# One full-width reciprocal a round on VectorE, and a multiplication on GpSimd that puts in the zeros of the other head

## The chip, the cores and the metric

The kernel runs on one core of a Trainium2 chip. The metric is the time of one execution on the device in microseconds; the median of several runs counts.

## What is computed

A cross-attention block and a mixture of experts over 8 batches of 512 tokens with 256 features. The attention has 16 heads of 16 features, a causal mask, and a softmax that runs over the queries, not over the keys: each key has one maximum and one sum.

```python
score = jnp.einsum('bhqd,bhkd->bhqk', qh, kh) / jnp.sqrt(jnp.float32(nd))
score = jnp.where(causal, score, -jnp.inf)
attn = jax.nn.softmax(score, axis=-2)
out = jnp.einsum('bhqk,bhkd->bhqd', attn, vh)
...
x = x + jnp.tanh(g_xattn[0]) * _L0_xattn_ref(_layernorm(x, axis=-1), ctx_1024, ctx_1024, ...)
x = x + jnp.tanh(g_ffn[0]) * _L0_ffn_ref(_layernorm(x, axis=-1), L0_ffn_gate_w, L0_ffn_expert_w)
```

The second part sends each token to the one of 8 experts with the highest score. Since the softmax normalises each key over the queries, the kernel does not divide the probabilities: it multiplies the rows of V by one over the key's sum.

## The kernel before, in words

Each engine has its instructions written out in order, with semaphores between them. A batch is worked off in ten rounds: two halves of the heads (`KD`), five rounds each (`ROUNDS`). A round takes one or two blocks of 64 keys, and for each of four pairs of heads (`PAIRS`, index `g`) the 128 partitions of a tile hold 64 keys of one head of the pair and 64 keys of the other. So a round has 4 or 8 tiles.

For a tile, TensorE computes the scores (L807) and adds the mask (L823), into one of six PSUM banks; VectorE takes the negated maximum of each partition (`maxes`, L1334); ScalarE takes the exponential into `probs` and its sum into `z_sum` (L1087). A bank is used again when its exponentials are done. When the four pairs of a round have their sums, VectorE inverts them (`invert_z`, L1338 to 1344). GpSimd multiplies V's rows by the result (`scale_v`, L586, one instruction of 128x128 for each block), and TensorE multiplies `v_scaled` with `probs` (L844) and adds up in `attn_ps`.

The two heads of a tile share the product: `v_scaled` has, for each pair, 32 columns, 16 for each head (`s`), and the part of the other head must be zero in each partition. That is what `z_inv` is for: its last axis is `s`, it is zeroed once (L1206), and each reciprocal writes only the half of the partitions and the `s` that belong together:

```python
for head in range(2):
    at = slice(64 * head, 64 * (head + 1))
    last = nc.vector.reciprocal(z_inv[at, slots, :, head], z_sum[at, slots, :])
last.then_inc(zinv_done, len(BLOCKS_OF[rnd]))
```

VectorE's order is written out in `iteration`: in round `rnd` the maxima of pair 0 and pair 1, then `invert_z` of the round before (in front of pair 2), then the maxima of pairs 2 and 3. Between them stand other pieces, by round: copies out of PSUM (`xhatT`, `ctxT`, `v_rows`), the statistics of x two batches ahead (L1350 to L1366), and for the batch before the residual sum (`add_y`, L1235), its statistics (L1253 to L1267) and the routing (L1272 to L1327).

GpSimd's order: in round `rnd` the scaling of the round before, and then by round the layernorm steps of two batches ahead (L521, L532, L543), the power for 1/sqrt (L560), the additions of a bias to `x_ring` (L554), and in round 9 four scatters of the routed rows to DRAM (L570). The scaling of round 9 stands behind those scatters.

TensorE's order interleaves with the scores and L844 the projections of the next batch (L703, L722), the transposes (L660) and the output projection, gate and ranks of the batch before (L735 to L774). These use one PSUM bank, `misc_ps`, in turn, with ScalarE (`stage_proj`, L1070) or VectorE emptying it.

Batch 0 stands apart, batches 1 to 5 are a hardware loop, 6 and 7 stand apart; in 7 the expert weights are transposed and combined (L790, L1410) in the place of the next batch's work. Behind the last batch comes the ending: output projection, routing, and 39 tiles of 128 rows through their experts (L1012, L1025, L1601), stored by GpSimd (L640).

## Time and profile before

| | |
|---|---|
| median of 3 runs | 488.03 us (487.15 to 488.52) |
| the profiled execution | 489.99 us |
| its span | 488.2 us |
| busy: TensorE, VectorE, ScalarE, GpSimd | 409.9, 350.4, 337.7, 195.2 us |
| mean granted clock of TensorE | 0.944 |

The profile shows one execution; the median is of other ones. "Busy" is the time in which an engine works on at least one instruction; the names in the rows are PE (TensorE), PEld (its weight loads), DVE (VectorE), ACT (ScalarE), POOL (GpSimd). In the timeline, neighbours of one line are merged, with their count behind an x, and idle time in front of a group stands in brackets, with what ended it. A start plus a duration can lie behind the start of the next row: then the two instructions overlapped.

### The profile page before, as it was taken

To read this page: it belongs to the slowest core of one execution; us is meant where nothing else is said; L and a number is where in the kernel's file an instruction comes from. 1 tells how busy PE (TensorE), PEld (TensorE's weight loads), DVE (VectorE), ACT (ScalarE), POOL (GpSimd) and SP (SyncE) were. 2 spreads that over 40 slices of the span, in tenths; PEclk is the share of its full clock that TensorE was granted. 3 is DMA by queue.
4 is the path that set the end of the run, shared out by engine and by line. 5 is a ranking of instruction groups with operands and counts; after the bars stand their busy time and mean duration, and the time that the engine had idled before them with its cause. 6 is when DMAs were issued, how large, how long until landed. Compare 5 with 4: busy or idle time off the path is not lost.

```text
span 488.2 us, 13142 instructions
## 1 busy us (share of the span) xinstructions
PE 409.9 (84%) x4094; PEld 238.0 (49%) x4094; DVE 350.4 (72%) x1113; ACT 337.7 (69%) x1174; POOL 195.2 (40%) x339
## 2 busy tenths in 40 slices
PE   5808899999899889988998899899988974888980
PEld 2504445455455544554554455455645541676860
DVE  5135857789798979897979788878988897362330
ACT  2204859888787879787878787887878694465730
POOL 5032334042623460545245434531161125167773
PEclk9965889999999999999999999999998996799995
DMA  6280112113121220223121311020111001377721
GB/s 205 44 289 13 45 21 70 44 44 88 26 64 48 81 59 28 59 70 87 43 47 39 87 43 43 3 83 0 43 49 40 1 2 44 104 229 222 226 92 34
DMA packets 43470, 34.90 MB, mean 71 GB/s; under 512 B 22022, under 2 KB 39567, under 8 KB 43440
## 3 DMA queue, kind: packets, MB, share of 16 engines
q1 hardware_dynamic: 39408, 25.41, 19.6%
q0 software_dynamic: 3456, 8.60, 4.9%
q10 hardware_dynamic: 576, 0.53, 0.3%
q8 instruction: 14, 0.23, 0.2%
q14 instruction: 16, 0.13, 0.1%
HBM read 17.00 MB, written 10.57 MB: 56 GB/s over the span
## 4 chain that ended last, share of the span: by engine, by line
issue 28%; PE 26%; DVE 24%; POOL 9%; ACT 7%; DMA 2%; SPq 2%; DVEq 0%; POOLq 0%; ACTq 0%
DVE neg_max L1334 15%; PE scores_ps L807 7%; PE misc_ps L703 5%; ACT probs L1087 5%; PE scores_ps L1025 3%; PE attn_ps L1025 3%; PE attn_ps L844 2%; POOL regions L570 2%; POOL v_scaled L586 2%; DVE z_inv L1343 2%; POOL out_x L640 2%; DVE v_rows L1223 1%; PE scores_ps L735 1%; PE misc_ps L660 1%; POOL x_ring L554 1%
## 5 line engine op out<-in xcount | busy, mean ns | idle before, releaser
L1087 ACT ACTIVATE probs<-scores_ps,neg_max 128x192 f32<-128x192 f32 (+7 forms) x512 | 251.8, 507 | 80.4 <-DVE neg_max L1334 76.8
L1334 DVE TENSOR_REDUCE neg_max<-scores_ps 128x1 f32<-128x192 f32 (+7 forms) x512 | 209.1, 448 | 49.2 <-PE scores_ps L823 46.6
L586 POOL TENSOR_TENSOR v_scaled<-v_rows,z_inv 128x128 f32<-128x128 f32 x128 | 49.5, 402 | 225.8 <-DVE z_inv L1343 225.3
L807 PE MATMUL scores_ps<-queriesT,keys 32*128 32x384 f32 (+7 forms) x1024 | 109.7, 453 | 12.7 <-ACT probs L1087 11.6
L1087 ACT ACTIVATION_READ_ACCUMULATOR probs<-scores_ps,neg_max 128x1 f32 x512 | 107.4, 210 | 0.0
L844 PE MATMUL attn_ps<-probs,v_scaled 128*32 128x512 f32 (+7 forms) x1024 | 81.7, 427 | 5.2 <-POOL v_scaled L586 5.2
L807 PEld LDWEIGHTS scores_ps<-queriesT,keys 32*128 32x128 f32 x1024 | 50.2, 187 | 57.4 <-ACT probs L1087 49.8
L640 POOL DMA_INDIRECT out_x<-probs x39 | 38.1, 976 | 13.6 <-issue 9.8
L703 PE MATMUL misc_ps<-xhatT,wq 128*128 128x512 f32 x56 | 29.2, 646 | 7.8 <-ACT stage L1070 7.4
L570 POOL DMA_INDIRECT regions<-x_rows,dest x32 | 31.5, 983 | 10.3 <-issue 10.3
L823 PEld LDWEIGHTS scores_ps<-causal_bf,mask_rows 32*128 32x128 bf16 x640 | 23.8, 94 | 24.0 <-issue 13.3
L1343 DVE RECIPROCAL z_inv<-z_sum 64x8 f32<-64x8 f32 (+1 forms) x160 | 28.9, 181 | 4.2 <-ACT probs L1087 2.9
L1145 ACT ACTIVATE h_rows<-probs 128x256 f32<-128x256 f32 x39 | 23.4, 603 | 11.8 <-DMA probs<-regions 11.8
L722 PE MATMUL misc_ps<-wv,ctxT 128*64 128x128 f32 x480 | 29.5, 276 | 2.4 <-DVE logitsT L1272 2.4
L722 PEld LDWEIGHTS misc_ps<-wv,ctxT 128*64 128x64 f32 x480 | 26.0, 137 | 10.3 <-DVE ranked L1283 5.0
L844 PEld LDWEIGHTS attn_ps<-probs,v_scaled 128*32 128x32 f32 x1024 | 22.5, 111 | 16.5 <-POOL v_scaled L586 6.6
L823 PE MATMUL scores_ps<-causal_bf,mask_rows 32*128 32x128 bf16 (+1 forms) x640 | 29.6, 206 | 0.0
L703 PE MATMUL misc_ps<-ctxT,wk 128*128 128x512 f32 x56 | 29.6, 653 | 0.0
L735 PE MATMUL misc_ps<-wo,attnT 128*128 128x256 f32 x112 | 27.9, 392 | 0.0
L735 PEld LDWEIGHTS misc_ps<-wo,attnT 128*128 128x128 f32 x112 | 20.1, 189 | 14.0 <-DVE ctxT L1387 9.4
L1350 DVE BATCH_NORM_STATS2 stats<-x_ring 128x6 f32 (+1 forms) x32 | 13.0, 421 | 16.3 <-DMA x_ring<-in_x 15.9
L1025 PE MATMUL scores_ps<-expertT,hT 128*128 x80 | 21.6, 392 | 2.3 <-ACT hT L1060 2.0
(174 smaller groups left out, 473.7 us busy)
## 6 DMA issues: line engine op xcount, KB each, us to landing
probs<-regions SPq DMA_DIRECT2D x39, 130.0 KB, 2.5
ctx_in<-in_ctx SPq DMA_DIRECT2D x8, 512.0 KB, 3.4
x_ring<-in_x SPq DMA_DIRECT2D x8, 512.0 KB, 4.3
keys<-stage SPq DMA_DIRECT2D x128, 32.0 KB, 2.1
queriesT<-stage SPq DMA_DIRECT2D x14, 256.0 KB, 2.4
expert_rows<-in_L_ffn_expert_w SPq DMA_DIRECT2D x1, 2048.0 KB, 11.4
out_x<-probs POOLq DMA_INDIRECT x39, 2.6
regions<-padding ACTq DMA_DIRECT2D x4, 130.0 KB
```

The lines of the kernel that those rows point to most:

```text
L570: nc.gpsimd.indirect_dma_start(regions[:, :], bass.IndirectOffsetOnAxis(ap=dest[:, t:t + 1], axis=0), x1_rows[:, t, :], None)\
L586: nc.gpsimd.tensor_tensor(v_scaled[:, slot].rearrange("p g (s d) -> p g s d", s=2), rows.rearrange("p a (g d) -> p (a g) d", d=HD).unsquee ...
L640: nc.gpsimd.indirect_dma_start(out_rows, bass.IndirectOffsetOnAxis(ap=rows_in[:, s, ID:ID + 1].bitcast(U32), axis=0), rows_in[:, s, 0:D], ...
L703: last = nc.tensor.matmul(bank("proj", j, c), w[:, k, P * m:P * (m + 1)], src[:, k, :], start=(k == 0), stop=(k == KD - 1))
L722: last = nc.tensor.matmul(bank("v", i, c)[64 * head:64 * (head + 1), P * kb:P * (kb + 1)], ctxT[:, k, keys], wv[:, k, :].rearrange("p (g s ...
L735: last = nc.tensor.matmul(bank("y", i, c)[:, D * t:D * (t + 1)], attnT[:, h, cols], wo[:, h, :], start=(h == 0), stop=(h == KD - 1))
L807: product = nc.tensor.matmul(score_columns(tiles[g] + m, queries(kb)), keys[h][rows, kb].rearrange("p s k -> p (s k)"), queriesT[h][rows, ...
L823: masked = nc.tensor.matmul(to, mask_rows[rows, c, :, :].rearrange("p s k -> p (s k)"), mask, start=False, stop=(c == 1))
L844: last = nc.tensor.matmul(attn_ps[32 * g:32 * (g + 1), KB * kb:T], v_scaled[:, slot, g, :], probs[:, slot, g, 0:queries(kb)], start=(kb == ...
L1025: last = nc.tensor.matmul(expert_banks[k % 2], hT[:, k % HT_SLOTS, half, :], expertT[:, half, bass.ds(e, 1), :].rearrange("p a f -> p (a f)"),
L1087: nc.scalar.activation(probs[:, slot, g, 0:L], score_columns(n, L), ACT.Exp, bias=neg_max[:, slot, g:g + 1], accum_out=z_sum[:, slot, g:g ...
L1334: nc.vector.tensor_reduce(neg_max[:, blk % RING, g:g + 1], score_columns(n, queries(KEY_BLOCKS[blk % NKB])), AX_X, ALU.max, negate=True).t ...
```

## The change

Three things. `z_inv` loses its last axis: VectorE computes one reciprocal a round over all 128 partitions. A constant, `head_half`, is one where partition and head belong together and zero elsewhere; four memsets make it in place of the one that zeroed `z_inv`. And GpSimd multiplies the reciprocals by it, into a new tile `z_parted` (`part_z`), waits for its own result, and scales V's rows by that as before. The semaphore `zinv_done` now counts rounds, and only `part_z` waits for it.

```diff
--- before.py
+++ after.py
@@ -140,7 +140,8 @@
         probs = sb("probs", [P, RING, PAIRS, T])
         neg_max = sb("neg_max", [P, RING, PAIRS])
         z_sum = sb("z_sum", [P, RING, PAIRS])
-        z_inv = sb("z_inv", [P, RING, PAIRS, 2])
+        z_inv = sb("z_inv", [P, RING, PAIRS])
+        z_parted = sb("z_parted", [P, RING, PAIRS, 2])
         attnT = sb("attnT", [P, KD, T])
         wq = sb("wq", [P, KD, D])
         wk = sb("wk", [P, KD, D])
@@ -156,6 +157,7 @@
         identity = sb("identity", [P, P])
         causal_bf = sb("causal_bf", [P, 2, KB], BF16)
         mask_rows = sb("mask_rows", [P, 2, 2, KB], BF16)
+        head_half = sb("head_half", [P, 2])
         minus_half = sb("minus_half", [P, TT])
         stats = sb("stats", [P, TT, 6])
         mean_var = sb("mean_var", [P, TT, 2])
@@ -265,6 +267,7 @@
         max_done = sem("max_done")
         exp_done = sem("exp_done")
         zinv_done = sem("zinv_done")
+        z_parted_done = sem("z_parted_done")
         v_scaled_done = sem("v_scaled_done")
         pv_done = sem("pv_done")
         attn_copied = [sem(f"attn_copied{h}") for h in range(KD)]
@@ -572,9 +575,19 @@
                     x1_rows[:, t, :], None)\
                     .then_inc(last_stored if isinstance(c, int) and c == B - 1 else regions_stored, 16)
 
+            def part_z(b, rnd):
+
+                n = len(BLOCKS_OF[rnd])
+                slots = slice(BLOCKS_OF[rnd][0] % RING, BLOCKS_OF[rnd][-1] % RING + 1)
+                pool.wait_ge(zinv_done, BATCH_ROUNDS * b + rnd + 1)
+                nc.gpsimd.tensor_tensor(
+                    z_parted[:, slots, :, :].rearrange("p r g s -> p (r g) s"),
+                    head_half[:].unsqueeze(1).to_broadcast([P, PAIRS * n, 2]),
+                    z_inv[:, slots, :].rearrange("p r g -> p (r g)").unsqueeze(2)
+                    .to_broadcast([P, PAIRS * n, 2]), ALU.mult).then_inc(z_parted_done, 1)
+
             def scale_v(b, blk):
 
-                pool.wait_ge(zinv_done, BLOCKS * b + blk + 1)
                 if not (isinstance(b, int) and BLOCKS * b + blk < RING):
                     pool.wait_ge(pv_done, BLOCKS * b + blk - RING + 1)
                 if blk == 0:
@@ -587,10 +600,12 @@
                     v_scaled[:, slot].rearrange("p g (s d) -> p g s d", s=2),
                     rows.rearrange("p a (g d) -> p (a g) d", d=HD).unsqueeze(2)
                     .to_broadcast([P, PAIRS, 2, HD]),
-                    z_inv[:, slot].unsqueeze(3).to_broadcast([P, PAIRS, 2, HD]),
+                    z_parted[:, slot].unsqueeze(3).to_broadcast([P, PAIRS, 2, HD]),
                     ALU.mult).then_inc(v_scaled_done, 1)
 
             def scale_round(b, rnd):
+                part_z(b, rnd)
+                pool.wait_ge(z_parted_done, BATCH_ROUNDS * b + rnd + 1)
                 for blk in BLOCKS_OF[rnd]:
                     scale_v(b, blk)
 
@@ -1203,7 +1218,9 @@
 
             def choose_heads():
 
-                nc.vector.memset(z_inv[:], 0.0)
+                for head in range(2):
+                    nc.vector.memset(head_half[64 * head:64 * (head + 1), head:head + 1], 1.0)
+                    nc.vector.memset(head_half[64 * head:64 * (head + 1), 1 - head:2 - head], 0.0)
                 dve.wait_ge(wv_loaded, 32)
                 for head in range(2):
                     at = slice(64 * head, 64 * (head + 1))
@@ -1338,10 +1355,7 @@
             def invert_z(b, rnd):
                 slots = slice(BLOCKS_OF[rnd][0] % RING, BLOCKS_OF[rnd][-1] % RING + 1)
                 dve.wait_ge(exp_done, TILES * b + UNIT_LAST[rnd, PAIRS - 1] + 1)
-                for head in range(2):
-                    at = slice(64 * head, 64 * (head + 1))
-                    last = nc.vector.reciprocal(z_inv[at, slots, :, head], z_sum[at, slots, :])
-                last.then_inc(zinv_done, len(BLOCKS_OF[rnd]))
+                nc.vector.reciprocal(z_inv[:, slots, :], z_sum[:, slots, :]).then_inc(zinv_done, 1)
 
             def x_stats_of(c, t):
                 if t == 0:
```

On VectorE, here is round 7 of the loop's body, from the product in front of the reciprocals (L1288, in the changed file L1305) to the next maxima behind them. Before:

```order
L1288 TENSOR_TENSOR ranked<-ranked,first_wins 128x32 [waits logits_read]
L1340 REGISTER_ALU
L1343 RECIPROCAL z_inv<-z_sum 64x8 [waits exp_done]
L1343 RECIPROCAL z_inv<-z_sum 64x8
L1334 TENSOR_REDUCE neg_max<-scores_ps 128x1 [waits scores_done2]
L1334 TENSOR_REDUCE neg_max<-scores_ps 128x1
L1241 REGISTER_ALU
L1293 TENSOR_REDUCE top_rank<-ranked 128x4 [waits route]
```

With the change (L1334 is now L1351, L1343 is L1358, L1293 is L1310):

```order
L1305 TENSOR_TENSOR ranked<-ranked,first_wins 128x32 [waits logits_read]
L1357 REGISTER_ALU
L1358 RECIPROCAL z_inv<-z_sum 128x8 [waits exp_done]
L1351 TENSOR_REDUCE neg_max<-scores_ps 128x1 [waits scores_done2]
L1351 TENSOR_REDUCE neg_max<-scores_ps 128x1
L1258 REGISTER_ALU
L1310 TENSOR_REDUCE top_rank<-ranked 128x4 [waits route]
```

One instruction of 64x8 is gone; nothing else has moved.

On GpSimd, the scaling behind round 7's wait in the loop, with what follows it. Before:

```order
L577 REGISTER_ALU
L586 ISA [waits pv_done,zinv_done]
L586 TENSOR_TENSOR v_scaled<-v_rows,z_inv 128x128
L577 REGISTER_ALU
L586 ISA [waits pv_done,zinv_done]
L586 TENSOR_TENSOR v_scaled<-v_rows,z_inv 128x128
L560 TENSOR_TENSOR x_rows<-x_eps,minus_half 128x4 [waits x1_var_eps]
L554 ISA [waits xhat_ready,wo_scaled]
```

With the change (`part_z` is L583, the scaling L599, the power L563):

```order
L582 REGISTER_ALU
L583 TENSOR_TENSOR z_parted<-head_half,z_inv 128x16 [waits zinv_done]
L592 REGISTER_ALU [waits z_parted_done]
L599 ISA [waits pv_done]
L599 TENSOR_TENSOR v_scaled<-v_rows,z_parted 128x128
L592 REGISTER_ALU
L599 ISA [waits pv_done]
L599 TENSOR_TENSOR v_scaled<-v_rows,z_parted 128x128
L563 TENSOR_TENSOR x_rows<-x_eps,minus_half 128x4 [waits x1_var_eps]
L557 ISA [waits xhat_ready,wo_scaled]
```

The product comes ahead of the two scalings and takes over their wait for `zinv_done`; the first scaling waits for the product, with its register and address instructions behind that wait.

## Rows read from the trace of the kernel before

**Rows 1.** The page: busy time by engine, TensorE's clock in 40 slices, chain by line.

```profile
PE 409.9 (84%) x4094; PEld 238.0 (49%) x4094; DVE 350.4 (72%) x1113; ACT 337.7 (69%) x1174; POOL 195.2 (40%) x339
...
PEclk9965889999999999999999999999998996799995
...
DVE neg_max L1334 15%; PE scores_ps L807 7%; PE misc_ps L703 5%; ACT probs L1087 5%; PE scores_ps L1025 3%; PE attn_ps L1025 3%; PE attn_ps L844 2%; POOL regions L570 2%; POOL v_scaled L586 2%; DVE z_inv L1343 2%; POOL out_x L640 2%; DVE v_rows L1223 1%; PE scores_ps L735 1%; PE misc_ps L660 1%; POOL x_ring L554 1%
```

**Rows 2.** Windows: stretch, busy us of PE, PEld, DVE, ACT, POOL, clock, DMA, GB/s.

```profile
143.60:189.90 46.30, 42.39 (x482) 23.47 (x478) 39.38 (x127) 37.61 (x139) 19.44 (x34) 1.00 0.20 57
```

**Rows 3.** Waits, 236.2 to 282.5: engine, what, releaser: us in total, times, longest.

```profile
POOL v_scaled L586 <- DVE z_inv L1343: 25.4, 9, 4.7
```

**Rows 4.** Chain in order of time, one batch: start us, us, what.

```profile
213.78 0.10 DVE z_inv L1343
...
213.90 0.20 DVE z_inv L1343
```

**Rows 5.** Timeline, VectorE, one round: start us, us, what [idle before <-releaser].

```profile
259.90 0.18 DVE L1288 TENSOR_TENSOR ranked<-ranked,first_wins 128x32 f32<-128x32 f32 x1
260.00 0.40 DVE L1343 RECIPROCAL z_inv<-z_sum 64x8 f32<-64x8 f32 x2
260.43 0.76 DVE L1334 TENSOR_REDUCE neg_max<-scores_ps 128x1 f32<-128x128 f32 x2
261.21 0.19 DVE L1293 TENSOR_REDUCE top_rank<-ranked 128x4 f32<-128x32 f32 x1
```

**Rows 6.** Instructions of L1343: ns least, median, most; starts; forms.

```profile
L1343 DVE RECIPROCAL z_inv<-z_sum x160: 135/183/202, 45.6 to 408.6; 64x8 f32<-64x8 f32 x96, 64x4 f32<-64x4 f32 x64
```

**Rows 7.** Timeline, GpSimd: a small instruction of the set-up, the power.

```profile
4.18 0.20 POOL L497 IOTA region_base<- 128x8 f32 x1
...
261.29 1.01 POOL L560 TENSOR_TENSOR x_rows<-x_eps,minus_half 128x4 f32<-128x4 f32 x1
```

**Rows 8.** Timeline: two scalings on GpSimd, and TensorE's use of the second.

```profile
260.58 0.76 POOL L586 TENSOR_TENSOR v_scaled<-v_rows,z_inv 128x128 f32<-128x128 f32 x2 [2.95 <-DVE z_inv L1343]
...
275.23 0.40 POOL L586 TENSOR_TENSOR v_scaled<-v_rows,z_inv 128x128 f32<-128x128 f32 x1
...
276.34 0.64 PE L844 MATMUL attn_ps<-probs,v_scaled 128*32 128x256 f32 x8
```

**Rows 9.** Timeline: VectorE beside GpSimd's additions in the loop, and in the ending.

```profile
262.58 0.47 DVE L1297 TENSOR_TENSOR onehot<-ranked,top_rank 128x32 bf16<-128x32 f32 x1
...
265.91 1.42 POOL L554 TENSOR_TENSOR x_ring<-x_ring,bo_all 128x256 f32 x2
265.93 0.73 DVE L1322 TENSOR_TENSOR seen<-seen,batch_seen 128x8 bf16<-128x8 bf16 x1
...
431.20 0.15 DVE L1322 TENSOR_TENSOR seen<-seen,batch_seen 128x8 bf16<-128x8 bf16 x1
```

**Rows 10.** Timeline, TensorE: where it waits in a batch.

```profile
239.90 0.66 PE L660 MATMUL misc_ps<-identity,ctx_in 128*128 128x128 f32 x4 [0.29 <-DVE x_rows L1235]
...
258.39 0.33 PE L760 MATMUL misc_ps<-identity,logitsT 128*128 128x128 f32 x1 [0.48 <-DVE v_rows L1223]
...
263.15 0.18 PE L768 MATMUL misc_ps<-onehot,earlier_bf 128*128 128x32 bf16 x1 [0.35 <-issue]
...
269.17 1.95 PE L703 MATMUL misc_ps<-xhatT,wq 128*128 128x512 f32 x4 [1.14 <-ACT stage L1070]
...
279.96 1.13 PE L807 MATMUL scores_ps<-queriesT,keys 32*128 32x128 f32 x10 [0.52 <-ACT probs L1087]
...
315.49 1.96 PE L703 MATMUL misc_ps<-xhatT,wq 128*128 128x512 f32 x4 [1.14 <-ACT stage L1070]
```

**Rows 11.** Timeline, ScalarE: last group of round 8.

```profile
267.43 0.42 ACT L1087 ACTIVATE probs<-scores_ps,neg_max 128x192 f32<-128x192 f32 x1 [0.58 <-DVE neg_max L1334]
```

**Rows 12.** Timeline, the end of the last batch.

```profile
412.70 0.42 POOL L586 TENSOR_TENSOR v_scaled<-v_rows,z_inv 128x128 f32<-128x128 f32 x1
...
413.18 1.08 PE L844 MATMUL attn_ps<-probs,v_scaled 128*32 128x256 f32 x8 [3.88 <-POOL v_scaled L586]
```

## The prediction

> **What bounds the kernel now.** I read the page first. TensorE is busy 84% of the span, VectorE 72%, ScalarE 69%, GpSimd 40%; its chain by lines says that the row maxima of VectorE (L1334) carry more of the path than any other line, and it names `z_inv` as well [rows 1]. So the bound is no single engine: it changes hands inside each batch. The windows view shows how regular this is: the five batches of the hardware loop pass alike, 46.3 us each (the Q1 projection starts at 269.17 and again at 315.49 [rows 10]), with 42.4 us of TensorE, 39.4 of VectorE and 37.6 of ScalarE in it [rows 2]. TensorE is idle for only 3.9 us of a batch, so no shortening of another engine can give more than that per batch.
>
> The waits view says that GpSimd sits idle for 25.4 us of such a batch, waiting for `z_inv` [rows 3]. Then the chain of waits, in order of time: in one batch it runs through six of the ten pairs of reciprocals, each time through the end of the first and the whole of the second; one pair stands in [rows 4]. I name a pair by the round whose maxima stand around it; it inverts the sums of the round before. Rounds 0, 2, 3, 6, 7 and 8 have theirs on the chain, the other four where another engine sets the pace.
>
> Then VectorE's timeline around such a pair [rows 5]. The reader should lay end against start. The multiplication of L1288 runs from 259.90 for 0.18 us, to 260.08, and the first reciprocal starts at 260.00: neighbours overlap by 0.08. The pair ends at 260.40 and the next maximum starts only at 260.43; the pair of maxima ends at 261.19 and L1293, the next reader of SBUF, starts only at 261.21. So around a reciprocal that starts at partition 64 VectorE loses its overlap three times: in front of the second reciprocal, behind it, and in front of the next instruction that reads SBUF.
>
> **The change, part by part.**
>
> *VectorE.* Of 160 reciprocals [rows 6] 80 go. A pair takes 0.40 us for 8 columns [rows 5]. The one that stays reads 128 partitions and as many columns; I give it the 0.18 to 0.20 us of one of now, since length here follows columns. The second, with its gap, is 0.21 us. If the lost overlaps (0.10 each: the 0.08 and the gap of 0.02 to 0.03) come back behind it, a round gives another 0.20, so 0.41 us; that is 4 us of VectorE in a batch. The bounds are 0.21 and 0.41; I take the upper one, as rows 5 show the gap only behind the half-width pair and an overlap elsewhere. The Trainium skill, "VectorE: DVE Perf Modes", section "Two Vector instructions with no wait between them", states a model that fits: an instruction whose first input from a memory, or output, starts in another 32-partition group than the last one waits until all earlier ones are done. Without that rule the 0.21 alone would be the sum.
>
> *GpSimd.* Each of 80 rounds gets one multiplication of 128x8 or 128x16, and the wait for its own result. The trace has no small product of this kind. Nearest rows: an IOTA of 128x8 0.20 us, the scaling of 128x128 about 0.36 to 0.40, and the power of 128x4 1.01 [rows 7, 8]. I take 0.15 to 0.2: the operation is the scaling's, on an eighth of its elements, and a power is another function. A semaphore costs GpSimd about 0.18 us (pair done 260.40, scaling starts 260.58 [rows 5, 8]); the first product has no address instruction behind its wait, the scaling still has. So `v_scaled` starts some 0.25 to 0.35 us later behind the reciprocal than now, which itself ends 0.2 earlier: about 0.1 net. Ends kept for the range: 0.2 and 1.2 us.
>
> What covers that: TensorE reads `v_scaled` 0.7 us after it is ready in the tightest round (275.63 against 276.34 [rows 8]; GpSimd comes there straight from four scatters, so two additions count), about 1.0 or more in the others. Behind the product in GpSimd's queue stand the scaling, the layernorm steps, `x_ring` and the scatters; all but the scaling have microseconds of room, except at the end (below). No DMA changes; SP's queue is untouched.
>
> *The shared path of the two engines.* L1322 takes 0.73 us beside a GpSimd addition (265.93, ends with that addition's first half), and 0.15 in the ending, where none runs; L1297 takes 0.47 beside another addition [rows 9]. Both are on the chain. With GpSimd 0.3 later behind the reciprocal, L1322, asked for 0.7 us behind the reciprocal's end, meets a scaling that is about to finish, no longer the addition: 0.4 to 0.5 us given back. L1297 meets the end of the power in place of the addition's middle: somewhere between 0.3 gained and 0.3 lost, which I put at nothing.
>
> *What a loop batch gains.* A gain of VectorE counts only where TensorE waits for it. Starting at L703 (269.17):
> - round 0: its reciprocal and one lost overlap behind the statistics give 0.4; TensorE waits 0.52 at 279.96 for exponentials that follow [rows 10]. Take 0.38.
> - round 2: 0.3 by then; TensorE waits 0.29 at 239.90 for the residual sum (same place one batch before). Take 0.29.
> - round 3: ScalarE is busy there; nothing.
> - rounds 6 to 8, where VectorE runs nearly without a stop: 0.27 + 0.33 + 0.33 for the reciprocals with the overlap behind them (the first has 4 columns and the shorter instruction of rows 6), 0.3 for the three held readers, 0.5 or more from L1322 and its like, about 1.8. TensorE's waits there are 0.48, 0.35 and 1.14 [rows 10], ScalarE's before its last exponentials of the stretch 0.58 [rows 11]. Then TensorE and ScalarE themselves bound it: take 0.40 + 0.33 + 0.50 = 1.23.
>
> Sum 1.90 us per batch.
>
> *The sum.* Five loop batches 9.5. Batch 6 has the same rounds 6 to 8 but no slack behind round 2: 1.3. Batch 7 transposes expert weights in VectorE's path too: 1.2 (both are estimates from the same waits). Batch 0 has one such pair on the chain: 0.3. At the end GpSimd is the path: reciprocal of round 8, scaling, four scatters, the last scaling at 412.70, and TensorE waited 3.88 us for it [rows 12]. There two products and their waits stand on the path, 0.6, less the 0.2 of the reciprocal: minus 0.4. The set-up's four one-column memsets in place of one I cost at nothing: VectorE waits for TensorE's transposes of x soon after; without that cover they would cost a few tenths. Together 9.5 + 1.3 + 1.2 + 0.3 - 0.4 = 11.9 us.
>
> The profiled execution took 489.99 us, so it would take 478.1; the median shown is 1.96 lower, 488.03, and would be **476.1**.
>
> **Rivals.**
>
> *Only the bare instruction goes.* Overlaps don't come back and the two engines meet as badly as before: 0.2 us in six rounds, 1.0 in a batch after round 3's loss. 5 x 1.0 + 0.8 + 0.7 + 0.2 - 0.4 = 6.3: **481.7**. For it: that the gaps come from the half width is read from order alone. Against: they stand behind every pair I looked at.
>
> *The two engines meet worse.* Each round GpSimd starts its work later and runs one instruction more, and L1297, L1267 and L1366 fall on it. If L1297 catches an addition from its start it takes 0.3 more, the others 0.2 each: 0.7 of 1.9 lost per batch, 488.03 - (5 x 1.2 + 1.5 + 0.3 - 0.4) = **480.6**. The Trainium skill, "SBUF — State Buffer", section "Who interferes with whom", speaks against the change in this way: a VectorE instruction with two inputs in SBUF, or in a two-port mode, and a GpSimd instruction that reads SBUF exclude each other for a whole instruction. Rows 9 agree that they do.
>
> *Slower: GpSimd's small product costs like its power.* If it takes 1.0 us [rows 7], with its wait `v_scaled` is 1.2 later. Round 9, behind the scatters, then misses its 0.7 by some 1.5 us, the two rounds with 1.0 of cover by 0.2 each: 1.9 in a batch, all that VectorE gains. The end pays 2.4 - 0.2: **490.2**. It decides from about 0.6 us per product. Against: other small GpSimd work of rows 7 takes 0.2.
>
> *Nothing moves*: the six places are ties with another path, 488 to 489.
>
> TensorE's clock is a loose end. It is at its upper level in the loop and falls in the slices around 370 and 410 us [rows 1]; waits shifted there may cost or save a microsecond.
>
> **How the numbers follow.** Forecast (471.5 to 479) 0.57; bare instruction or worse meetings (479 to 484) 0.25; more than forecast 0.05; 484 to 486.5 0.03; within 0.3% (1.5 us, about what a measurement can tell here) 0.05; slower 0.05. Faster is 0.90. The range 471.5 to 483.5 leaves out under 2 in 10.
>
> **What would show it.** In the changed profile: 80 reciprocals of 128 partitions near 0.19 us; the maximum behind one starts about 0.08 before its end (the 0.41 per round); the period of the loop 44.4 us in place of 46.30; TensorE's waits at the K1 projection, now 1.14, and at L807 behind round 0, now 0.52, smaller; L1322 well below 0.73. A product on GpSimd over 0.6 us, TensorE waiting for `v_scaled` inside the loop, or a period over 45.5 would prove me wrong. If the period is right and the total is not, look at the two GpSimd products of the last batch and at the clock.

## The result, and the profile after

The changed kernel takes **471.26 us** (median of 4, 469.15 to 472.30); the kernel before, 487.59. The ratio is 0.9652, 95% interval 0.9614 to 0.9690. The prediction was 476.1 us, range 471.5 to 483.5: the direction was right, the time is 4.8 us below the forecast, and it lies just below the range. The profiled execution of the changed kernel took 472.09 us, 17.90 less than that of before; the account below is of this difference. The kernel before isn't steady to a microsecond: its executions beside the later runs took 483.03 to 489.62 us, those up to 485.91 at a mean granted clock of 0.958, most of the others at 0.951 or 0.948. So differences of one or two microseconds between medians tell little, and the period of the loop, which is the same from batch to batch, tells more.

First the page of the changed kernel: busy time by engine, and the chain by engine. TensorE is half of the chain now (26% before), VectorE 7% (24%); the last block is the chain before.

```profile
PE 403.9 (86%) x4094; PEld 238.1 (51%) x4094; DVE 319.8 (68%) x1036; ACT 333.9 (71%) x1174; POOL 212.2 (45%) x419
...
PE 50%; issue 17%; ACT 11%; POOL 8%; DVE 7%; DMA 3%; SPq 2%; POOLq 0%; ACTq 0%; DVEq 0%
```

```profile
issue 28%; PE 26%; DVE 24%; POOL 9%; ACT 7%; DMA 2%; SPq 2%; DVEq 0%; POOLq 0%; ACTq 0%
```

Windows, one loop batch from one Q1 projection (L718, before L703) to the next; it answers [rows 2]:

```profile
257.95:301.76 43.81, 41.92 (x479) 23.55 (x479) 35.64 (x117) 37.12 (x137) 21.59 (x44) 1.00 0.18 48
```

The period fell from 46.30 to 43.81 us, and VectorE's work in it from 39.38 to 35.64. Of the 3.74 that VectorE lost 2.49 reached the end. On TensorE these 2.49 are 2.02 us less idle time (3.91 to 1.89) and 0.47 less busy time (42.39 to 41.92), for the same instructions. Now the timelines of VectorE and GpSimd around one reciprocal, to be laid beside [rows 5, 8] (start, duration, what):

```profile
249.92 0.18 DVE L1305 TENSOR_TENSOR ranked<-ranked,first_wins 128x32 f32<-128x32 f32 x1
250.02 0.20 DVE L1358 RECIPROCAL z_inv<-z_sum 128x8 f32<-128x8 f32 x1
250.14 0.70 DVE L1351 TENSOR_REDUCE neg_max<-scores_ps 128x1 f32<-128x128 f32 x2
250.76 0.17 DVE L1310 TENSOR_REDUCE top_rank<-ranked 128x4 f32<-128x32 f32 x1
```

```profile
250.30 0.22 POOL L583 TENSOR_TENSOR z_parted<-head_half,z_inv 128x16 f32<-128x16 f32 x1 [2.12 <-DVE z_inv L1358]
250.77 0.76 POOL L599 TENSOR_TENSOR v_scaled<-v_rows,z_parted 128x128 f32<-128x128 f32 x2 [0.26 <-POOL z_parted L583]
251.49 1.01 POOL L563 TENSOR_TENSOR x_rows<-x_eps,minus_half 128x4 f32<-128x4 f32 x1
```

The maximum starts 0.12 us behind the start of the reciprocal, where it was 0.43 behind the start of the pair (260.00 to 260.43), and L1310 starts 0.08 before the maxima end (250.84). Both overlaps behind the reciprocal are back; the third place, in front of the second reciprocal, is gone with it. All rounds show the same: from the start of the reciprocals to the start of the maximum behind them the median over 79 of the 80 rounds was 0.42 us and is 0.11. The product takes 0.22 us, and `v_scaled` starts 0.55 behind the end of the reciprocal in place of 0.18.

All reciprocals and products of the run (count, then ns least, median, most), and the four short VectorE steps that can meet GpSimd's work:

```profile
L1358 DVE RECIPROCAL z_inv<-z_sum x80: 144/186/204, 45.4 to 390.5; 128x8 f32<-128x8 f32 x48, 128x4 f32<-128x4 f32 x32
...
L583 POOL TENSOR_TENSOR z_parted<-head_half,z_inv x80: 192/215/221, 45.7 to 395.1; 128x16 f32<-128x16 f32 x48, 128x8 f32<-128x8 f32 x32
...
L1314 DVE TENSOR_TENSOR onehot<-ranked,top_rank x8: 181/184/193, 120.7 to 411.2; 128x32 bf16<-128x32 f32 x8
...
L1339 DVE TENSOR_TENSOR seen<-seen,batch_seen x8: 152/350/352, 123.6 to 413.2; 128x8 bf16<-128x8 bf16 x8
...
L1344 DVE CAST dest<-dest_f x8: 170/392/420, 124.7 to 413.3; 128x4 uint32<-128x4 f32 x8
...
L1268 DVE COPY x_rows<-ids x8: 162/436/449, 104.4 to 404.2; 128x4 uint32 x5, 128x4 uint32<-128x4 uint32 x3
```

L1339 (L1322 before) fell from 0.73 to 0.35 us, L1314 (L1297) from 0.47 to 0.18 [rows 9]. But L1344 and L1268, 0.15 and 0.17 before, now take 0.39 and 0.44: the meetings moved.

TensorE's waits in that batch (us, times, longest). It is idle for 1.9 us of it, where it had 3.9. The first row counts the wait at either end of the stretch, so it is one of 0.53 a batch:

```profile
PE misc_ps L718 <- ACT stage L1085: 1.1, 2, 0.5
PE scores_ps L822 <- ACT probs L1102: 0.9, 3, 0.4
PE misc_ps L737 <- DVE logitsT L1289: 0.4, 1, 0.4
```

The end of the batch on the chain of waits (start, duration, what). What TensorE waits for there is now ScalarE, which works with hardly a gap, and no piece of VectorE stands behind 297.18:

```profile
296.41 0.77 DVE neg_max L1351 x2
...
297.60 1.36 ACT probs L1102 x6
298.95 0.04 issue
299.00 1.04 ACT probs L1102 x4
...
300.32 0.55 ACT probs L1102 x2
300.88 0.04 issue
300.92 0.70 ACT stage L1085
301.62 0.14 issue
301.76 0.67 PE misc_ps L718
```

**The 17.90 us by stage**, from the starts of the Q1 projections: the start of batch 1 is at 82.72 (was 83.95), of batch 6 at 301.76 (315.49), the last projection at 345.61 (360.97), and the spans are 470.3 and 488.2. So:

| Stage | Before | After | Gain | Predicted |
|---|---|---|---|---|
| up to batch 1 | 83.95 | 82.72 | 1.23 | 0.3 |
| five loop batches | 231.54 | 219.04 | 12.50 | 9.5 |
| batch 6 | 45.48 | 43.85 | 1.63 | 1.3 |
| batch 7 and the ending | 127.2 | 124.7 | 2.5 | 0.8 |

### The profile page after: what moved, and what is told of

The parts are those of the page before. It is cut to its first block, busy times and chain, and to the rows that moved or that the text cites. A ratio compares the mean times of both kernels' runs of the same rounds, so it can differ in the third digit from the quotient of the medians.

```text
span 470.3 us, 13100 instructions
## 1 busy us (share of the span) xinstructions
PE 403.9 (86%) x4094; PEld 238.1 (51%) x4094; DVE 319.8 (68%) x1036; ACT 333.9 (71%) x1174; POOL 212.2 (45%) x419
## 4 chain that ended last, share of the span: by engine, by line
PE 50%; issue 17%; ACT 11%; POOL 8%; DVE 7%; DMA 3%; SPq 2%; POOLq 0%; ACTq 0%; DVEq 0%
PE scores_ps L822 14%; ACT probs L1102 8%; PE attn_ps L859 7%; PE misc_ps L718 7%; PE misc_ps L737 5%; DVE neg_max L1351 5%; PE misc_ps L750 5%; PE scores_ps L1040 3%; PE attn_ps L1040 3%; PE scores_ps L838 2%; PE misc_ps L675 2%; POOL out_x L655 2%; POOL regions L573 2%; DMA probs<-regions 1%; POOL v_scaled L599 1%
## 5 line engine op out<-in xcount | busy, mean ns | idle before, releaser
L1351 DVE TENSOR_REDUCE neg_max<-scores_ps 128x1 f32<-128x192 f32 (+7 forms) x512 | 207.3, 444 | 66.1 <-PE scores_ps L838 65.6
L1102 ACT ACTIVATION_READ_ACCUMULATOR probs<-scores_ps,neg_max 128x1 f32 x512 | 109.0, 213 | 0.0
L583 POOL TENSOR_TENSOR z_parted<-head_half,z_inv 128x16 f32<-128x16 f32 (+1 forms) x80 | 16.9, 211 | 176.1 <-DVE z_inv L1358 175.9
L599 POOL TENSOR_TENSOR v_scaled<-v_rows,z_parted 128x128 f32<-128x128 f32 x128 | 49.6, 403 | 16.3 <-POOL z_parted L583 14.0
L718 PE MATMUL misc_ps<-xhatT,wq 128*128 128x512 f32 x56 | 28.9, 642 | 3.9 <-ACT stage L1085 3.9
L718 PE MATMUL misc_ps<-ctxT,wk 128*128 128x512 f32 x56 | 29.2, 647 | 0.0
```

Source lines behind the costliest of these rows:

```text
L599: nc.gpsimd.tensor_tensor(v_scaled[:, slot].rearrange("p g (s d) -> p g s d", s=2), rows.rearrange("p a (g d) -> p (a g) d", d=HD).unsquee ...
L718: last = nc.tensor.matmul(bank("proj", j, c), w[:, k, P * m:P * (m + 1)], src[:, k, :], start=(k == 0), stop=(k == KD - 1))
L1102: nc.scalar.activation(probs[:, slot, g, 0:L], score_columns(n, L), ACT.Exp, bias=neg_max[:, slot, g:g + 1], accum_out=z_sum[:, slot, g:g ...
L1351: nc.vector.tensor_reduce(neg_max[:, blk % RING, g:g + 1], score_columns(n, queries(KEY_BLOCKS[blk % NKB])), AX_X, ALU.max, negate=True).t ...
```

## The experiments

All times are medians against the kernel before on the same chip; the period is that of the loop, between two Q1 projections of the profiled execution.

| Kernel | Time, us | Ratio to before (95%) | Period, us |
|---|---|---|---|
| before | 487.42 to 488.58 | | 46.30 |
| the change | 471.26 | 0.965 (0.961 to 0.969) | 43.81 |
| e1_halves | 484.38 | 0.995 (0.991 to 0.999) | 45.54 |
| e2_columns | 470.47 | 0.969 (0.960 to 0.977) | 43.84 |
| e3_no_product | 475.21 | 0.976 (0.967 to 0.985) | 44.06 |
| e4_upper_first | 482.22 | 0.989 (0.979 to 0.999) | 45.32 |
| g2_before_residual_early | 481.76 | 0.990 (0.984 to 0.996) | 45.60 |
| g5_before_early_upper_first | 479.95 | 0.982 (0.980 to 0.985) | 45.31 |
| g1_residual_early | 470.35 | 0.968 (0.959 to 0.976) | 43.80 |
| g4_early_no_product | 468.27 | 0.960 (0.957 to 0.962) | 43.81 |
| e5_product_twice | 471.13 | 0.967 (0.960 to 0.974) | 43.81 |
| f2_scale_before_scatters | 473.59 | 0.971 (0.964 to 0.977) | 43.81 |
| r1_change_again | 470.18 | 0.962 (0.959 to 0.965) | 43.80 |

**Is it the instruction or its start at partition 64?** e2_columns:

```diff
-                nc.vector.reciprocal(z_inv[:, slots, :], z_sum[:, slots, :]).then_inc(zinv_done, 1)
+                for g in (slice(0, 2), slice(2, 4)):
+                    last = nc.vector.reciprocal(z_inv[:, slots, g], z_sum[:, slots, g])
+                last.then_inc(zinv_done, 1)
```

> The changed kernel with two reciprocals a round again, but both of 128 partitions, each on two of the four head pairs: as many instructions as before, no start at partition 64. Theory A (a start at partition 64 costs VectorE three overlaps a round, 0.08 to 0.1 us each): the second instruction overlaps the first and costs 0.1 us a round, the maximum behind starts about 0.08 before its end; 0.5 to 0.7 us of a batch come back: period 44.4, time 473.5 to 476. Rival B (the gain is the instruction alone): 0.2 us in each round and the gain is gone: period 46.0 or more, time 485 to 488.

470.47 us: nothing came back, less than even theory A expected. VectorE's timeline in it:

```profile
296.38 0.19 DVE L1334 TENSOR_TENSOR place<-place,onehot 128x32 f32<-128x32 f32 x1
296.48 0.24 DVE L1359 RECIPROCAL z_inv<-z_sum 128x4 f32<-128x4 f32 x2
296.63 0.73 DVE L1351 TENSOR_REDUCE neg_max<-scores_ps 128x1 f32<-128x192 f32 x2
297.27 0.18 DVE L1338 TENSOR_REDUCE dest_f<-place 128x4 f32<-128x32 f32 x1
```

Two reciprocals span 0.24 us together, and the maximum starts 0.15 behind the start of the first. A second instruction of full width costs VectorE 0.03 us; the pair of half width cost 0.31 more than one. Over all rounds the median from the first reciprocal to the maximum is 0.14 us, against 0.11 for the single one and 0.42 for the pair of half width. Rival B is out.

**VectorE's part undone, GpSimd's kept.** e1_halves:

```diff
-                nc.vector.reciprocal(z_inv[:, slots, :], z_sum[:, slots, :]).then_inc(zinv_done, 1)
+                for head in range(2):
+                    at = slice(64 * head, 64 * (head + 1))
+                    last = nc.vector.reciprocal(z_inv[at, slots, :], z_sum[at, slots, :])
+                last.then_inc(zinv_done, 1)
```

> The changed kernel with VectorE's part undone: two reciprocals of 64 partitions a round again, each for its half of the partitions, while GpSimd keeps the product and the wait for it. Theory A (the time comes from VectorE's reciprocals): the loop's period goes back to 46.1 to 46.6 us and the whole to 486.5 to 489.5, a little above the kernel before for the product at the end. Rival M (a good part of the 2.5 us a batch comes from GpSimd starting 0.3 to 0.4 us later, so that L1339 and L1314 meet its additions less): those stay short (0.35 and 0.18) and 0.8 of 2.5 us a batch is kept: period 45.5, time 481 to 483.

Period 45.54: 0.76 us of the 2.49 a batch are there with no reciprocal saved, as rival M said. Its 481 to 483 for the whole was too low: batches 6 and 7 gain nothing, since L1314 takes 0.71 and 0.65 us there, and the ending pays for the product. In the loop L1314 takes 0.18 and L1339 0.15. So GpSimd's lateness alone is worth something.

**GpSimd's part undone, VectorE's kept.** In e3_no_product the scaling reads `z_inv` for both heads, so the zeros of the other head are left out:

```diff
-                    z_parted[:, slot].unsqueeze(3).to_broadcast([P, PAIRS, 2, HD]),
+                    z_inv[:, slot].unsqueeze(2).unsqueeze(3).to_broadcast([P, PAIRS, 2, HD]),
...
-                part_z(b, rnd)
-                pool.wait_ge(z_parted_done, BATCH_ROUNDS * b + rnd + 1)
+                pool.wait_ge(zinv_done, BATCH_ROUNDS * b + rnd + 1)
```

> The changed kernel without GpSimd's product and wait: the scaling reads z_inv for both heads, so the other head's half of v_scaled isn't zeroed (left out). Theory A: TensorE has cover of over 0.5 us in all rounds of the loop, so the loop keeps its 43.8 us but for the places where the two engines meet; at the end 0.55 us go: 470.3 to 471.2. Rival M: with GpSimd back at its old distance from the reciprocal, L1339 meets the additions again (0.6 to 0.73 us) and the loop pays 0.3 us a batch: period 44.1, time 472 to 473. Rival P (the product does hold TensorE somewhere in the loop): period 43.4 or less, time under 469.5.

With less work it is slower: 475.21 us (its executions 472.14 to 475.97, the change's 469.15 to 472.30), period 44.06. The loop pays 0.25 a batch, near what rival M priced, but at another place than it named. Timelines of VectorE and GpSimd at the one-hot compare, first in e1_halves, then here:

```profile
304.06 0.18 DVE L1314 TENSOR_TENSOR onehot<-ranked,top_rank 128x32 bf16<-128x32 f32 x1
...
304.12 0.72 POOL L557 TENSOR_TENSOR x_ring<-x_ring,bo_all 128x256 f32 x1
```

```profile
297.59 0.77 DVE L1313 TENSOR_TENSOR onehot<-ranked,top_rank 128x32 bf16<-128x32 f32 x1
...
297.59 1.40 POOL L557 TENSOR_TENSOR x_ring<-x_ring,bo_all 128x256 f32 x2
```

The compare that starts 0.06 us ahead of the addition takes 0.18; the one that starts with it takes 0.77 and ends 0.07 behind the addition's first half (297.59 + 0.70 = 298.29). L1338 (L1339 in the change), for which rival M feared, took 0.15. Of the rest of the 4 us 0.6 lies ahead of batch 1 and 1.9 behind the last Q1 projection (span 474.2 less 347.59 is 126.6, against 124.7), where the granted clock was at its lower level, 0.50, for longer (about 358 to 365 us in place of 357 to 361). That the product's absence caused this is not shown, and r1_change_again below speaks against reading it so.

**The meetings alone.** g2_before_residual_early, the kernel before with GpSimd's `residual` moved:

```diff
+                    if rnd == 1:
+                        residual(b, (0, 1))
+                    if rnd == 2:
+                        residual(b, (2, 3))
...
-                    if rnd == 7:
-                        residual(b, (0, 1))
-                    if rnd == 8:
-                        residual(b, (2, 3))
```

> The kernel before with GpSimd's residual additions in rounds 1 and 2 instead of 7 and 8: the meetings alone, with both reciprocals kept and no product. Theory: L1322 falls from 0.73 to 0.15 to 0.35 and L1297 from 0.47 to 0.18 to 0.3, 0.6 to 0.9 us of VectorE's critical stretch: period 45.4 to 45.8, time 482.5 to 485. It would show that what e1_halves kept of the gain (0.76 us a batch) is the meetings. Rival (what e1_halves kept has another cause): period 46.2 to 46.3, 487 to 488.

Period 45.60, 481.76 us: 0.70 us a batch, with L1297 at 0.18 and L1322 at 0.15 in each batch. It agrees with what e1_halves kept (0.76). The 5.66 us of its median hold more than five times 0.70: its batch 1 starts at 81.69 in place of 83.95. The same edit on the changed kernel, g1_residual_early:

> The changed kernel with GpSimd's residual additions in rounds 1 and 2 instead of 7 and 8, so that the routing steps of VectorE in rounds 7 and 8 meet none of them. Theory (the meetings cost time): L1339 stays 0.15 to 0.35 and the copies of dest and ids, 0.39 and 0.45 now, fall back to 0.15: 0.2 to 0.5 us a batch: period 43.3 to 43.6, time 468 to 470.5. Rival (VectorE has slack by now, TensorE and ScalarE bound the batch): period 43.8, time 470.5 to 471.5; or new meetings in rounds 1 and 2 make it worse.

Period 43.80, as the rival said. L1344 is back at 0.15, L1339 stays at 0.34 (it meets a scaling, not an addition), and none of it reaches TensorE. The time, 470.35, is the same within the interval. And without the product as well, g4_early_no_product:

> g1_residual_early without GpSimd's product and wait (the other head's zeros left out, as in e3_no_product). With no residual addition in rounds 7 and 8 the product can't change a meeting there. Theory (the product is worth or costs nothing by itself): period 43.8 as with it, where e3_no_product had 44.06 for its collision of 0.76 us at the one-hot compare; the end gains 0.5: within 1 us of g1_residual_early. Rival (the product or its wait cost the loop something that a meeting had made up for): period 43.5 or less.

Period 43.81 again, 468.27 us; the profiled spans of g4 and g1 are both 466.2. So with the meetings out of the way the product costs the loop nothing, and the two parts add up: 46.30 to 45.60 (meetings), 45.60 to 43.81 (the reciprocals, g2 to g4), 0.70 + 1.79 = 2.49. Windows of one batch, g2_before_residual_early, then g4_early_no_product:

```profile
172.89:218.49 45.60, 42.41 (x479) 23.46 (x479) 38.75 (x127) 37.63 (x137) 19.40 (x35) 1.00 0.21 58
...
124.63:168.44 43.81, 41.92 (x478) 23.54 (x479) 35.14 (x117) 37.11 (x137) 19.45 (x35) 1.00 0.21 60
```

**How much cover the product has.** e5_product_twice calls `part_z` and its wait twice:

> The changed kernel with GpSimd's product and its wait done twice a round, so v_scaled is another 0.45 to 0.5 us later. Theory (the product lies under cover, and its worth or harm is only where the two engines meet and at the end): TensorE doesn't wait for v_scaled in the loop; period within 0.3 of 43.8 to either side by the meetings; the end pays 0.5 to 1.0: 470 to 474. Rival (the cover is used up): TensorE waits for v_scaled in the rounds behind the scatters, period 44.3 or more, time over 474.

Period 43.81, 471.13 us. TensorE does wait for `v_scaled` now, once in a batch for 0.4 us (row below), but its wait for exponentials shrinks from 0.9 to 0.3, and the period stays. The rival's sign appeared, its price didn't: a wait was exchanged. The three steps L1339, L1344 and L1268 are shorter here too, 0.16, 0.21 and 0.18 us; but g4_early_no_product, where they take 0.15 to 0.17 and no product stands, has the same period, so they hide no cost of the product.

```profile
PE attn_ps L861 <- POOL v_scaled L599: 0.4, 1, 0.4
```

**The order of the halves.** e4_upper_first is the kernel before with `for head in (1, 0)`:

> The kernel before with its two reciprocals in the other order, partitions 64 to 127 first. Theory A (an instruction whose operands start at another partition than the last ones waits for the end of all before it): of the three lost overlaps the two behind the pair go and one in front of it comes: the maximum starts 0.08 before the end of the pair, the next reader of SBUF overlaps too, 0.1 us a round or more: period 45.4 to 45.9, time 482 to 485.5. Rival B (overlap is lost by the half width or by the second instruction, whatever the order): 487 to 488, the maximum starts 0.02 behind the pair as before.

482.22 us, period 45.32, and its timeline shows the overlaps that theory A named: the maximum starts 0.08 before the pair's end at 302.39, L1293 0.08 before the maxima's end at 303.01, while the first reciprocal starts only behind L1288. Over all rounds the median from the pair's start to the maximum is 0.33 us, against 0.42 before.

```profile
301.76 0.18 DVE L1288 TENSOR_TENSOR ranked<-ranked,first_wins 128x32 f32<-128x32 f32 x1
301.98 0.41 DVE L1343 RECIPROCAL z_inv<-z_sum 64x8 f32<-64x8 f32 x2
302.31 0.70 DVE L1334 TENSOR_REDUCE neg_max<-scores_ps 128x1 f32<-128x128 f32 x2
302.93 0.17 DVE L1293 TENSOR_REDUCE top_rank<-ranked 128x4 f32<-128x32 f32 x1
```

By the Trainium skill, "VectorE: DVE Perf Modes", section "Two Vector instructions with no wait between them", an instruction waits for the end of all earlier ones when its first input from a memory, or its output, starts in another 32-partition group than the last one of that memory; that rule says of either order and of e2_columns which neighbours overlap, and the rows of all three traces above agree. But the time of e4_upper_first (four executions, 476.97 to 484.00) is no proof of the price, since its meetings changed too. Without the additions in rounds 7 and 8, g5_before_early_upper_first:

> g2_before_residual_early with partitions 64 to 127 inverted first: e4_upper_first without its meetings. Theory: from 45.60 us the period falls by the two overlaps that come back a round (0.09 behind the pair, 0.1 before the next reader of SBUF) at the places where TensorE waits, 0.5 to 0.9 us: 44.7 to 45.1, time 477 to 480. Rival (e4_upper_first's 0.98 us a batch were mostly meetings): period 45.3 or more, 480.5 to 482.

A miss of the theory: period 45.31, only 0.29 below g2, as the rival said. The order's gain on VectorE is there, but L1322, the copy of ids and L1267 take 0.32, 0.35 and 0.61 us, where g2 had 0.15, 0.18 and 0.37: new meetings, with a scaling and with GpSimd's layernorm steps. What the two overlaps are worth without any meeting wasn't measured.

**The end of the last batch.** f2_scale_before_scatters is the changed kernel with `scale_round(b, 9)` ahead of the four scatters in batch 7. It was meant to be faster than both kernels:

```diff
                     if rnd == 9 and not first:
+                        if isinstance(b, int) and b == B - 1:
+                            scale_round(b, 9)
                         for t in range(TT):
                             scatter(b - 1, t)
...
-            scale_round(B - 1, BATCH_ROUNDS - 1)
```

> The changed kernel with, in the last batch alone, GpSimd's product and scaling of round 9 ahead of the four scatters. In the changed kernel TensorE waits 4.99 us there for v_scaled and the granted clock falls to its lower level inside that wait (392 to 400 us). Theory: the values times probabilities start 4.3 us earlier, at 391.6; the sum of batch 7 then waits for the scatters instead, which start 0.9 later and land near 398: 3 us gained, up to 4.5 if the output projection keeps the upper clock: 466.5 to 468.5, loop period unchanged at 43.8. Rival: the planning of the experts or the last scatters set the end: no change, 470.5 to 471.5.

A miss on the other side: 473.59 us. TensorE's last use of `v_scaled` starts at 390.87 in place of 395.89, and the first sum of batch 7 at 397.71 in place of 401.61. Then it is lost again. ScalarE gets the first expert's rows, which are gathered behind the scatters, at 401.72 in place of 401.16, the first expert product starts at 406.74 in place of 406.36 and takes 2.07 us for 1.13, and the clock is at its lower level from about 404 to 411:

```profile
401.72 0.60 ACT L1161 ACTIVATE h_rows<-probs 128x256 f32<-128x256 f32 x1 [9.11 <-DMA probs<-regions]
...
406.74 2.07 PE L1041 MATMUL scores_ps<-expertT,hT 128*128 x4 [2.45 <-ACT hT L1076]
```

So TensorE's 4.99 us wait for `v_scaled` is on the chain and still isn't worth 4.99. The four scatters start 0.96 us later, the first at 391.23 in place of 390.27, and the first expert's rows come 0.56 later. How much of the rest is the clock's isn't separated here.

**TensorE's clock.** The change once more, 5 executions, 468.26 to 471.15 us:

> The changed kernel once more, for the spread that TensorE's clock gives. Theory: the period is 43.8 us in every execution, and the whole moves between 469 and 472.5 with the length of the stretches at the lower clock before 62 us, near 358 us and behind 391 us; where the first of them ends by 44 us, batch 1 starts at 81 us in place of 82.7. Rival: the start of batch 1 stays at 82.7 and the spread comes from the loop.

Windows of the changed kernel, then of r1_change_again, which is the same program (after the duration: busy times, clock, DMA share, GB/s). A clock of 1.00 is the upper level, 2.4 GHz, 0.50 the lower, 1.2 GHz, and a value between them is a stretch with both:

```profile
28.00:44.00 16.00, 5.10 (x33) 3.51 (x34) 7.72 (x27) 3.49 (x9) 6.38 (x10) 0.55 0.55 184
44.00:48.00 4.00, 4.00 (x20) 1.58 (x24) 3.22 (x10) 2.85 (x11) 0.59 (x2) 0.68 0.01 2
...
56.00:62.00 6.00, 5.40 (x30) 2.55 (x31) 2.37 (x8) 3.85 (x17) 5.00 (x10) 0.57 0.04 12
...
356.00:361.00 5.00, 4.84 (x33) 2.37 (x34) 3.54 (x11) 3.93 (x19) 0.74 (x3) 0.66 0.00 0
```

```profile
28.00:44.00 16.00, 5.81 (x33) 3.76 (x34) 8.43 (x28) 3.64 (x10) 6.38 (x10) 0.50 0.51 172
44.00:48.00 4.00, 4.00 (x36) 2.12 (x38) 3.37 (x12) 3.94 (x16) 0.59 (x2) 0.90 0.01 2
...
56.00:62.00 6.00, 5.78 (x63) 2.49 (x63) 2.37 (x7) 3.91 (x16) 3.76 (x8) 1.00 0.00 1
...
352.00:358.50 6.50, 6.50 (x33) 3.49 (x34) 3.74 (x11) 4.48 (x19) 0.97 (x3) 0.50 0.00 0
```

In r1 the clock rises earlier (0.90 against 0.68 in 44 to 48 us) and doesn't fall from 56 to 62 us; batch 1 starts at 78.56 in place of 82.72, earlier still than the 81 expected. Of these 4.2 us 0.7 stand already ahead of the loading's end: TensorE's first work behind it starts at 37.25 in place of 37.95. The clock then falls for 6.5 us in batch 7, and what lies behind the last Q1 projection takes 126.8 us in place of 124.7. The same program moves by 4.2 us in its start and 2.1 in its end, at the same period. The stretches of different clock lie in both, so a good part of the spread is the clock's, as far as two traces tell; the median of r1 lies within 1.1 us of the first one all the same, for start and end went opposite ways.

## Why the prediction was right or wrong

**VectorE, 0.41 us a round: right in sum, wrong in its parts.** I gave 0.21 to the second instruction and 0.20 to lost overlaps. e2_columns shows 0.03 for a second instruction that isn't held (it needn't wait for the end of the one in front), so nearly all is the start at partition 64. (Each of its instructions has half the columns too; one of 4 columns takes 0.14 to 0.18 us and one of 8 0.17 to 0.20 in the changed kernel, so that explains little.) From the start of the reciprocal to the maximum it was 0.43 and is 0.12, and 0.1 more in front of the next reader. The rival "only the bare instruction goes" (481.7) had its premise upside down: the instruction is the cheap part.

**GpSimd's product, 0.15 to 0.2: nearly right** (0.22), and so is the delay, 0.37 against 0.25 to 0.35. It has cover in the loop: TensorE waits nowhere for `v_scaled`, and a second product with its wait, about 0.5 us more, leaves the period at 43.81. The slower rival (490.2) needed 0.6 us a product and is out.

**The end, minus 0.4: right in sign, a little high.** From the last count of rows on TensorE (at 405.84 before and 388.29 after) to the last use of `v_scaled` it took 7.34 us and takes 7.60, 0.26 lost; in e1_halves, with both halves, 7.92 (400.34 to 408.26), 0.58 lost, the 0.6 of the two products.

**"L1322 0.4 to 0.5 given back": nearly right** (0.38). **"L1297, which I put at nothing": wrong**, it gave 0.29. I had its bounds, 0.3 to either side, and took the middle, but around the start of an addition there is no middle: a step that starts ahead of it isn't held at all, one that starts with it waits for the whole first half, and one that comes inside it for what is left of the half (0.47 us before, 0.31 us behind the addition's start). Taking the additions away is worth 0.70 us of the period (g2), where my sum had "0.5 or more" of VectorE's time for L1322 and its like. The new meetings of L1344 and L1268 cost TensorE nothing: g1 takes L1344's away and g4 L1268's too, at the same period. The rival "the two engines meet worse" (480.6) named a real mechanism with the wrong sign; e3_no_product shows that it could have gone that way. The rule of the Trainium skill, "SBUF — State Buffer", section "Who interferes with whom", fits these traces (0.18 and 0.77 us for the same compare), but it gives no sign for a change: that hung on 0.06 us of position.

**The term that failed is "What a loop batch gains", 1.90 us against 2.49.** By its own steps, from TensorE's starts in a batch, counted from the Q1 projection: round 0 gave 0.22 (predicted 0.38), round 2 0.38 (0.29), round 3 0.18 (0), the stretch from there to the gate 0.15 (0), rounds 6 to 8 1.57 (1.23). The step "then TensorE and ScalarE themselves bound it: take 0.40 + 0.33 + 0.50" is the largest miss. I had VectorE's gain there at 1.8 us and cut it to 1.23 by single waits. The trace after answers wait by wait: the 0.48 in front of the transpose of `logitsT` and the 0.35 in front of the ranks are gone whole, and the 1.14 fell to 0.53, so they gave 0.48 + 0.35 + 0.61 = 1.44, and the remaining 0.13 is shorter busy time of TensorE, which I hadn't counted at all and which no run explains. (The wait of 1.14 is in front of the Q1 projection, for K1's result to leave the bank; "at the K1 projection" names it loosely.) And round 3, "ScalarE is busy there; nothing", still moved by 0.18; why wasn't tested. Five times 0.59 is about 2.95 of the 6.0 us by which the profiled difference exceeds the sum; batch 6 is another 0.33.

**Batch 0 and the ending, predicted 0.3 and 0.8, came at 1.23 and 2.5.** Up to batch 1, nothing of the 0.93 over the term can be put down to the change: the same program moves by 4.2 us there. The "loose end" of the clock, given "a microsecond" in the prediction, is several. In batch 7 up to the last use of `v_scaled` the gain was 1.9 us (1.2 less 0.4 predicted); L1314 and L1339 there fell from 0.35 and 0.62 to 0.18 and 0.16, which I hadn't counted for that batch (L1344 rose from 0.15 to 0.42), and the remaining 0.6 lies behind it, where the output projection ran mostly at the lower clock in both traces (5.56 us after, 6.26 before). How much of batch 7's share is the change's and how much the clock's stays open.

**The range.** No step of the sum gives its low end, 471.5. With VectorE's whole 1.8 in rounds 6 to 8 of six batches, 0.57 more in each (3.4 in all), and 2 us of clock, it would have reached to 470.7 by my own numbers. The measured median is 0.24 below the range, less than the start alone moved between two executions.

**What was to be seen:** 80 reciprocals near 0.19 us (0.186), the maximum 0.08 before the end (0.08), L1322 well below 0.73 (0.35), the wait at the Q1 projection and L807's behind round 0 smaller (0.53 and 0.42): all as said. The period, 44.4 predicted, was 43.81.

## What to carry to other kernels

Before counting instructions, look at start against end of neighbours on an engine: one that starts at another partition than its neighbours (64 here) can cost far more than its own work, and the cheapest cure may be to keep both and cut them another way (e2_columns). Where two engines exclude each other, ask where in the other's instruction each short step falls: what it costs jumps where the short step changes from just ahead of the other's instruction to just behind its start (0.59 us for 0.06 us of position here), so its place in the sum is two cases, not a middle. And where an engine runs nearly without a stop, don't give each wait behind it a guessed share: here two waits vanished whole and the third gave 0.61 of 1.14, where 0.50 had been taken.

## What the runs showed of the hardware

Two reciprocals of 128x4 columns in a row take 0.24 us from the first's start to the second's end, one of 128x8 takes 0.20, and two of 64x8, on 64 partitions each, 0.40. A VectorE compare of 128x32 took 0.18 us when it started 0.06 us before a GpSimd addition (e1_halves) and 0.77 when it started with it (e3_no_product). A GpSimd product of 128x16 takes 0.22 us, and 0.26 pass behind it until the scaling that waits for it starts. Between 56 and 62 us the granted clock of the same program fell to its lower level in one execution (mean 0.57) and stayed at the upper one in another, though TensorE was busy 5.40 and 5.78 of the 6 us, and had been busy 0.74 of 2 us both from 55 to 57 in the first and from 54 to 56 in the second. In r1_change_again it was at the lower level from 352 to 358.5 us with TensorE busy throughout, behind a stretch of 4 us in which TensorE was busy 2.80. No trace here tells what decides it.

The fastest version that was run and computes the same is within the spread of the change itself: e2_columns, g1_residual_early and e5_product_twice, at 470.35 to 471.13 us, can't be told from its 470.18 and 471.26. g4_early_no_product, at 468.27, leaves the zeros out.
